# A six-layer graph network: block numbers and first edges read into registers for a chunk of 12 groups at once

### What is the reference?

```python
xp = (x @ W).reshape(n, H, C)
al_src = (xp * a_src).sum(-1)
al_dst = (xp * a_dst).sum(-1)
e = jax.nn.leaky_relu(al_src[s] + al_dst[d], NEG_SLOPE)
m = jax.ops.segment_max(e, d, num_segments=n)
p = jnp.exp(e - m[d])
denom = jax.ops.segment_sum(p, d, num_segments=n)
alpha = p / denom[d]
out = jax.ops.segment_sum(alpha[:, :, None] * xp[s], d, num_segments=n)
```

### Which lines change?

The block number of a group was read by TensorE ahead of its `expand` and by VectorE ahead of its `add`, and VectorE read the first group's once more in `shrink_sums`; SyncE read the first edge of a group ahead of its attribute load (in `conv` alone). Now a helper reads all the values of a chunk in one call: on TensorE at the chunk's first `expand`, on VectorE in `shrink_sums` (in the step in which the chunk is summed, after its second group), on SyncE at the chunk's first attribute load. The registers of an older chunk are let go.

```diff
+    def values_of(tab, ch, engine, most):
+
+        _, values = nc.values_load_multi_w_load_instructions(tab[0:1, BASE[ch]:BASE[ch + 1]], engines=[engine],
+                                                             min_val=0, max_val=most)
+        return values
+
@@ sync
             def attributes(ch, r, g):
-                n = BASE[ch] + g
-                first = sp.value_load(T.e0[0:1, bass.ds(n, 1)], min_val=0, max_val=E)
+                if g == 0:
+                    firsts[ch] = values_of(T.e0, ch, mybir.EngineType.SP, E)
+                    firsts.pop(ch - 1, None)
+                first = firsts[ch][g]
@@ vector
             def add(i, g):
                 m = BASE[i] + g
-                block_of = v.value_load(T.blk[0:1, bass.ds(m, 1)], min_val=0, max_val=NB - 1)
                 v.wait_ge(s("scat"), m + 1)
                 v.nop(nofuse=True)
                 v.wait_ge(s("added"), m + SCB)
-                here = acc[:, bass.ds(block_of, 1), :].rearrange("p o f -> p (o f)")
+                here = acc[:, bass.ds(blocks[i][g], 1), :].rearrange("p o f -> p (o f)")
                 v.tensor_tensor(here, here, sc_ps[:, m % SCB, 0:F], ALU.add).then_inc(s("added"), 1)
@@ vector, shrink_sums
                 v.wait_ge(s("shrink"), ch + 1)
-                block_of = v.value_load(T.blk[0:1, bass.ds(BASE[ch], 1)], min_val=0, max_val=NB - 1)
+                blocks.pop(ch - 2, None)
+                blocks[ch] = values_of(T.blk, ch, mybir.EngineType.DVE, NB - 1)
+                block_of = blocks[ch][0]
@@ tensor
             def expand(i, r, g, use):
 
                 n = BASE[i] + g
-                block_of = pe.value_load(T.blk[0:1, bass.ds(n, 1)], min_val=0, max_val=NB - 1)
-                mine = nd[:, bass.ds(block_of, 1), :].rearrange("p o w -> p (o w)")
+                if g == 0:
+                    blocks.pop(i - 1, None)
+                    blocks[i] = values_of(T.blk, i, mybir.EngineType.PE, NB - 1)
+                mine = nd[:, bass.ds(blocks[i][g], 1), :].rearrange("p o w -> p (o w)")
```

More of the change, by code:

```diff
@@ L490, in _ @@
         def _(sp):
+            firsts = {}
             def landed(ch):
@@ L591, in _ @@
         def _(v):
+            blocks = {}
             mc = Chain(v, s("dve_max"), {"gat": 5, "dot": 2, "conv": 2, "gatv2": 6}[kind])
```

### What does the profiler show before the change?

How to read it: one execution, slowest core, us unless ns; L and a number is a source line. 1 busy time by engine, 2 the same in 40 slices (tenths; PEclk the granted TensorE clock), 3 DMA queues, 4 the chain that set the end, 5 groups by cost and what they waited for, 6 DMA issues and landing times. The chain is left out here.

```text
span 8777.5 us, 112988 instructions
## 1 busy us (share of the span) xinstructions
PE 5027.1 (57%) x21094; PEld 3773.3 (43%) x21094; DVE 4560.4 (52%) x15579; ACT 1437.9 (16%) x4116; POOL 5068.8 (58%) x5195
## 2 busy tenths in 40 slices
PE   2788878535556635556634444454655655456555
PEld 2444444424344423444423434443555553455454
DVE  2666666535444534444543333364666656455555
ACT  0677777300000000000000000032000000000000
POOL 3466655066666456666646666635666663666664
PEclk6999999867776767766765555566666766676777
DMA  2555555155555545556534444412444443555654
GB/s 62 146 157 158 156 155 152 35 160 184 183 179 182 169 134 182 180 180 184 179 105 143 138 136 139 138 48 63 133 134 133 135 132 101 159 176 176 176 178 146
DMA packets 658472, 1273.42 MB, mean 145 GB/s; under 512 B 233372, under 2 KB 383009, under 8 KB 657695
## 3 DMA queue, kind: packets, MB, share of 16 engines
q1 hardware_dynamic: 449232, 745.47, 26.9%
q0 software_dynamic: 205312, 519.10, 22.4%
q10 hardware_dynamic: 3280, 1.64, 0.1%
HBM read 1136.22 MB, written 129.49 MB: 144 GB/s over the span
## 5 line engine op out<-in xcount | busy, mean ns | idle before, releaser
L485 POOL DMA_INDIRECT gat_ring<-tab,gat_ixb x2562 | 2433.3, 950 | 1454.9 <-issue 794.0
L896 PE MATMUL gat_sc_ps<-gat_ring,gat_plain 128*128 128x264 f32 (+1 forms) x5124 | 1829.0, 509 | 918.9 <-DVE gat_ring L670 504.1
L896 PEld LDWEIGHTS gat_sc_ps<-gat_ring,gat_plain 128*128 128x128 f32 x5124 | 1195.8, 278 | 1112.7 <-issue 975.8
L485 POOL DMA_INDIRECT conv_ring<-tab,conv_ixb x854 | 814.4, 954 | 694.3 <-issue 322.1
L485 POOL DMA_INDIRECT dot_ring<-tab,dot_ixb x854 | 838.9, 982 | 569.7 <-issue 261.3
L485 POOL DMA_INDIRECT gatv_ring<-tab,gatv_ixb x854 | 841.7, 986 | 471.6 <-issue 283.6
L679 DVE TENSOR_TENSOR acc<-acc,gat_sc_ps 128x264 f32 (+1 forms) x1281 | 489.8, 382 | 1111.1 <-remote 544.8
L879 PE MATMUL conv_ex_ps<-nd,conv_ohT 128*128 x1708 | 580.0, 463 | 359.4 <-ACT conv_ohT L979 163.7
L670 DVE TENSOR_TENSOR gat_ring<-gat_ring,gat_p_ps 128x520 f32<-128x520 f32 (+1 forms) x1281 | 762.3, 595 | 3.8
L896 PE MATMUL gatv_sc_ps<-gatv_ring,gatv_plain 128*128 128x132 f32 x1708 | 411.3, 384 | 437.6 <-DVE gatv_ring L665 281.3
L896 PE MATMUL dot_sc_ps<-dot_ring,dot_plain 128*128 128x132 f32 x1708 | 410.2, 383 | 431.1 <-DVE dot_ring L670 292.8
(11 more groups left out here) (443 smaller groups left out, 7078.8 us busy)
## 6 DMA issues: line engine op xcount, KB each, us to landing
gat_turned<-d_turned SPq DMA_DIRECT2D x318, 512.0 KB
gat_plain<-d_plain SPq DMA_DIRECT2D x318, 512.0 KB
d_turned<-conv_ohT SPq DMA_DIRECT2D x427, 128.0 KB
d_plain<-conv_oh SPq DMA_DIRECT2D x427, 128.0 KB
gatv_turned<-d_turned SPq DMA_DIRECT2D x106, 512.0 KB
gatv_plain<-d_plain SPq DMA_DIRECT2D x106, 512.0 KB
dot_turned<-d_turned SPq DMA_DIRECT2D x106, 512.0 KB
dot_plain<-d_plain SPq DMA_DIRECT2D x106, 512.0 KB
```

The source lines that it names most:

```text
L485: gp.indirect_dma_start(out=ring[:, r, t, 0:width], out_offset=None, in_=table[:, :], in_offset=bass.IndirectOffsetOnAxis(ap=ixb[:, r, t:t ...
L896: last = pe.matmul(sc_ps[:, m % SCB, 0:F], which[:, u, :], rows, start=(u == 0), stop=(u == 1))
```

### What were the times without the change?

| | |
|---|---|
| median of 3 runs | 8789.7 us (8780.74 to 8801.6) |
| profiled execution | 8779.33 us, span 8777.5 us |
| TensorE (PE) busy | 5027.1 us (57%), 21094 instructions |
| VectorE (DVE) busy | 4560.4 us (52%), 15579 instructions |
| ScalarE (ACT) busy | 1437.9 us (16%) |
| GpSimd (POOL) busy | 5068.8 us (58%), 5195 instructions |
| all instructions | 112988 |
| mean granted TensorE clock | 0.714 of full speed |

### What happened to the run time?

New time over old: 1.025, so slower.

The median of 8 runs is 9012.6 us (8978.8 to 9020.4) beside 8784.4 us for the kernel before: ratio 1.025, 95% interval 1.0236 to 1.0264. The change makes the kernel 228 us slower. The forecast was 8725 us, faster.

A forecast was written before the change was run, and what follows sets the result against it. No engine full, GpSimd nearest; VectorE and TensorE, handing groups to one another, and long holes hold back the scatters. A tenth of VectorE's 0.73 ms saving, about 60 us to 70 us, gives 8725 us, between 8590 and 8860 us.

The forecast's parts named there:

- No engine is full, GpSimd comes nearest, and it waits for slots that the scatters free: Gat layers: 2562 gathers need about 3.2 ms of GpSimd's 3.9 ms; the rest waits for ring slots not yet freed.
- the 0.7 ms: GpSimd in a gat layer: time put down to waits for ring slots that the scatters had not yet freed.
- One load takes about one load's time for all 12, and the checks stay: VectorE's batched read: 0.3 + 12 x 0.21 = 2.9 us, against 6.2 us for 12 single reads.
- Shorter reads save 3.3 us a chunk on VectorE's sequencer, and a tenth of it is gained: VectorE's reads over 222 chunks: 0.73 ms saved, mostly off the path, so about 60 us to 70 us gained.
- The tenth of 0.73 ms: Share of VectorE's sequencer saving taken as gained, put at about 60 us to 70 us.
- TensorE gains about as much as VectorE: TensorE's sequencer: batched reads save about as much as VectorE's 0.73 ms.
- The strongest other side: 12 loads issued one by one, 6.2 us exposed per chunk: about 8900 us; chance of slower by over 0.2%: 0.30.
- a tenth of 222 x 6.2 us: Exposed part of the 1.4 ms of reads if the 12 loads run one after the other, making about 8900 us.

### Why was the prediction wrong?

The main cause: a batched read puts the range checks of 12 values in one row, during which the engine's sequencer issues nothing else. On VectorE that piece lasts 4.5 us and on TensorE 4.3 us, once in each of 222 chunks (less in the 18 that have only 6 or 7 groups), and the engine runs dry in it. With the loads still batched but each value checked at its use, the kernel took 8745.9 us beside 8787.3 us before the change (ratio 0.9954); with the checks in one row on all three engines it took 9012.6 us beside 8784.4 us. So the batched load is not the harm, it gives about 41 us. The row of checks costs some 267 us, which takes that gain back and leaves the loss of 228 us.

Point by point, as the prediction had it:

- *No engine is full, GpSimd comes nearest, and it waits for slots that the scatters free.* The first half holds: GpSimd's busy time hardly changed (5068.8 and 5023.5 us) while the span grew by 232 us. The waits for slots are there but smaller than the 0.7 ms put to them: in the gat layers before (1900 to 5700 us) a scatter ended 176.9 us of GpSimd's waiting ahead of gathers, and 260.4 us after. The trace puts the rest down to other causes or to none.
- *One load takes about one load's time for all 12, and the checks stay.* The shape was right: the number of loads on each of TensorE and VectorE fell from one for each value to 222, and the checks stayed at 2562. The size was short. The load takes 0.85 us, not 0.3 us, and a check comes every 0.31 us on VectorE (12 starts from 890.4 to 893.8 us), not every 0.21 us, because the gap between two instructions was left out. The piece is 4.5 us, not 2.9 us.
- *Shorter reads save 3.3 us a chunk on VectorE's sequencer, and a tenth of it is gained.* This is the step that failed. The saving is about right: a single read lasts some 0.6 us with its gaps (3313.3 to 3313.9 us for one), 12 of them some 7 us, and the piece 4.5 us: about 3 us less in a chunk. But the prediction said that the piece stops the engine in every chunk, and put no price on that stop. The sum scaled a saving down when the change also moves the time. One by one, a read ran while the previous operation still worked: ahead of the rescalings of the sums, where VectorE now reads its 12 values, its own sequencer had kept it idle for only 26.2 us in all (2.7 + 23.5). As one piece the reading is covered only by what is already issued: 998.9 us of idle time at the same place. With VectorE's piece alone the kernel took 8901.0 us, 114 us more than before. (The tenth of 0.73 ms is 73 us; the forecast of 8725 us took 65.)
- *TensorE gains about as much as VectorE.* It is where most is lost. With TensorE's piece alone the kernel took 8986.8 us, 200 us more, 125 of them in the conv layer. There one first expansion of a chunk was held 3.58 us. Others waited for it: between 300 and 1500 us, VectorE's waits for expansions rose from 50.4 to 113.0 us and ScalarE's for scatters from 119.3 to 259.1 us. TensorE was busy 972 of 1200 us before, so little slack absorbs a stop. On top of it the granted clock, 1.00 before that stop, was 0.50 in the 3 us in which work resumed, the lower level of 1.2 GHz in place of 2.4 GHz, and four matmuls took 2.51 us where the same four took 1.35 us ahead of the stop. Matmuls of 300 to 1500 us average 0.312 us (937.38 / 3005) beside 0.296 us (972.06 / 3286); 0.016 us over the layer's 3416 expansion and scatter matmuls makes about 55 us of longer matmuls, an estimate. How much of it is within the 125 us is not shown. The Trainium skill, "TensorE: Matmul & The Clock Gate", section on the HAM clock gate, says the array is at half rate by default and activity releases it. The trace agrees: the clock fell while TensorE stood and was 1.00 again some 5 us after work resumed. The kernel before shows such falls too, but fewer (mean 0.99, with TensorE's piece 0.93).
- *The strongest other side: 12 loads one after the other, 6.2 us exposed, 8900 us.* The direction and the mechanism (a piece with nothing beneath it) were named, under a condition that did not hold. A single load with its checks in a row was enough. Its sum came out short too: a tenth of 222 x 6.2 us is 138 us, which makes 8930 us.
- *SyncE was left out of the sum.* Its piece alone gave 8823.8 us, 37 us more, nearly all of it in the conv layer (35 us). There SyncE also issues the stores whose buffers VectorE reuses, and that wait rose from 166.0 to 229.6 us between 300 and 1500 us. That this wait is how the piece costs time was not tested.

The three engines' pieces, alone, cost 114 + 200 + 37 = 351 us; together they cost 228 us. The holes may overlap, as an engine that stands anyway can make its checks at the same time; no run took two engines together, so that is not shown.

Length is what counts most. TensorE's reads in three pieces of 4, 1.5 us each, made no difference (8890.2 beside 8886.0 us, ratio 1.0004, on a chip where the kernel before is slower), with every check kept. The piece of 12 moved into the middle of the step still cost 119 us there (ratio 1.0125), most of it in the conv layer. Whether the place explains why that is less than the 200 us at the chunk's start stays open, as the two were measured on two chips. Which buffer or wait absorbs the short stop was not isolated.

### What carries over to other kernels?

When several small sequencer steps are gathered into one, compare the length of the gathered piece with the work already issued ahead of it, not only the sums: here, on TensorE, pieces of 4 values cost nothing and pieces of 12 cost 119 us on the same chip and 200 us on another, at another place. Batch the loads, which are cheap together, and leave the checks where the values are used. Look first at the layer in which an engine is nearly full: the conv layer, with TensorE busy 81% of the time, held half of the loss.

### What did the runs show of the hardware?

- A TENSOR_LOAD of one value from SBUF took 305 ns (VectorE) and 301 ns (TensorE), of 4 values 332 ns, of 12 values 849 to 851 ns.
- In the batched read the same register work took 183 ns on VectorE (median of 12) and 146 ns on TensorE, and an assertion 23 ns and 18 ns. The Trainium skill, "Advanced Engine Details and Errata", section Clock Domains, gives VectorE's sequencer 0.96 GHz and the others 1.2 GHz, a ratio of 1.25; the trace agrees with 183 / 146 = 1.25.
- A stop of TensorE of 3.6 us in the conv layer was followed by 6 us at a granted clock of 0.50, and the mean over 1200 us of that layer was 0.93 with a piece of 12 in every chunk, where it was 0.99 before. A fall to 0.51 also came in the kernel before, behind a stop of 1.5 us.
